# Middle node stage of a two-layer graph network: the VectorE work of a step dealt out to GpSimd, ScalarE and wider instructions

## What was changed

The operands and the results stay the same; who computes them, in what order, and with how many instructions changes.

- GpSimd adds the first bias to the input rows (`xb`, two steps ahead) and the skip bias to the normalized rows (`x1b`), and issues the stores of k, v and of the node rows; SyncE issues the store of q.
- ScalarE normalizes, as x times `rstd` plus `shift` where `shift` is minus the mean times `rstd`, and makes the three bf16 parts of q.
- VectorE empties the three PSUM banks with three instructions instead of nine (`p_w` is one tensor over three banks), and the sum of skip rows and normalized rows comes with one of them.
- In VectorE's program the instructions of step j = s + 1 and those of step s now alternate: behind `den` of step j comes the wait for the matmuls of step s, then `q` of s, `rec` of j, `kv` of s, and so on to `shift` of j. `y`, `mv`, `rstd` and `shift` have three buffers.

```diff
--- before.py
+++ after.py
@@ -856,28 +856,39 @@
 
     agg = st.sb("m_agg", [P, NBLK, NBLK, H, HC])
     xin = st.sb("m_xin", [P, NBLK, NBLK, D])
+    xb = st.sb("m_xb", [P, NBLK, NBLK, D])
     den = st.sb("m_den", [P, NBLK, H])
     rec = st.sb("m_rec", [P, NBLK, H])
     att = st.sb("m_att", [P, NBLK, D])
-    attb = st.sb("m_attb", [P, NBLK, D])
-    y = st.sb("m_y", [P, NBLK, D])
+    y = st.sb("m_y", [P, NBLK, NBLK, D])
+    stats = st.sb("m_stats", [P, NBLK, 6])
+    mv = st.sb("m_mv", [P, NBLK, NBLK, 2])
+    std = st.sb("m_std", [P, NBLK])
+    rstd = st.sb("m_rstd", [P, NBLK, NBLK])
+    shift = st.sb("m_shift", [P, NBLK, NBLK])
     x1t = st.sb("m_x1t", [P, NBLK, P])
+    x1b = st.sb("m_x1b", [P, NBLK, NBLK, D])
     node = st.sb("m_node", [P, NBLK, NBLK, NODE1])
     kv = st.sb("m_kv", [P, NBLK, NBLK, 2 * D])
+    q = st.sb("m_q", [P, NBLK, D])
+    left = [st.sb(f"m_left{i}", [P, NBLK, D]) for i in range(2)]
+    qparts = st.sb("m_qparts", [P, NBLK, NBLK, PARTS, D], BF16)
     p_t = st.ps("m_p_t", [P, NBLK, P])
-    p_w = [st.ps(f"m_p_w{b}", [P, 4 * D]) for b in range(NBLK)]
-    qparts = st.sb("m_qparts", [P, NBLK, NBLK, PARTS, D], BF16)
-    q = st.sb("m_q", [P, NBLK, D])
-    split = Split(nc, st, "m_split", [P, NBLK, D])
-    q_done = st.sem("m_q_done")
-    ln = LayerNorm(nc, st, "m_ln")
+    p_w = st.ps("m_p_w", [P, NBLK, 4 * D])
     loaded = st.ring_sems("m_loaded", NBLK)
-    stored = st.ring_sems("m_stored", NBLK)
-    scaled, den_done, rec_done = st.sem("m_scaled"), st.sem("m_den_done"), st.sem("m_rec_done")
-    att_done, attb_done, y_done = st.sem("m_att_done"), st.sem("m_attb_done"), st.sem("m_y_done")
-    x1_done, t_mm, x1t_done = st.sem("m_x1_done"), st.sem("m_t_mm"), st.sem("m_x1t_done")
-    w_mm, split_done, node_done = st.sem("m_w_mm"), st.sem("m_split_done"), st.sem("m_node_done")
+    stored_n = st.ring_sems("m_stored_n", NBLK)
+    stored_q = st.ring_sems("m_stored_q", NBLK)
+    scaled, passed, sp_passed = st.sem("m_scaled"), st.sem("m_passed"), st.sem("m_sp_passed")
+    xb_done, den_done, rec_done, att_done, y_done = (st.sem("m_" + n) for n in ("xb_done", "den_done", "rec_done", "att_done", "y_done"))
+    stats_done, mv_done, std_done, rstd_done, shift_done = (
+        st.sem("m_" + n) for n in ("stats_done", "mv_done", "std_done", "rstd_done", "shift_done"))
+    x1_done, x1b_done, t_mm, x1t_done, w_mm = (st.sem("m_" + n) for n in ("x1_done", "x1b_done", "t_mm", "x1t_done", "w_mm"))
+    kv_done, node_done, q_done, left_done, part_done = (st.sem("m_" + n) for n in ("kv_done", "node_done", "q_done", "left_done", "part_done"))
     steps = BLOCKS // NBLK
+
+    def over_blocks(row):
+        return row.unsqueeze(1).to_broadcast([P, NBLK, D])
+
     with nc.Block() as block:
 
         @block.sync
@@ -885,10 +896,50 @@
             def step(j, p):
                 if has(j, -NBLK, steps):
                     sp.wait_ge(y_done, j - NBLK + 1)
+                    gate(sp, sp_passed)
                 sp.dma_start(agg[:, p, :, :, :].rearrange("p b h c -> p b (h c)"), step_rows(agg0, j)).then_inc(loaded[p], 16)
                 sp.dma_start(xin[:, p, :, :], step_rows(a["x_rows"], j)).then_inc(loaded[p], 16)
+                if has(j, -2, steps):
+                    o = (p - 2) % NBLK
+                    sp.wait_ge(part_done, PARTS * (j - 1))
+                    gate(sp, sp_passed)
+                    sp.dma_start(step_rows(q_table, j - 2), qparts[:, o, :, :, :].rearrange("p b i c -> p b (i c)")).then_inc(stored_q[o], 16)
 
             over_ring(sp, steps, NBLK, step)
+            for j in range(steps - 2, steps):
+                sp.wait_ge(part_done, PARTS * (j + 1))
+                gate(sp, sp_passed)
+                sp.dma_start(step_rows(q_table, j), qparts[:, j % NBLK, :, :, :].rearrange("p b i c -> p b (i c)")).then_inc(stored_q[j % NBLK], 16)
+            for p in range(NBLK):
+                sp.wait_ge(stored_q[p], laps(steps - NBLK + p, p, NBLK, 16))
+
+        @block.gpsimd
+        def _(pool):
+            def step(s, p):
+                if has(s, 2, steps):
+                    n = (p + 2) % NBLK
+                    pool.wait_ge(loaded[n], laps(s + 2, n, NBLK, 32))
+                    if has(s, -1, steps):
+                        pool.wait_ge(y_done, s)
+                    nc.gpsimd.tensor_tensor(xb[:, n, :, :], xin[:, n, :, :], over_blocks(k.bias0[:, :]), ALU.add).then_inc(xb_done, 1)
+                if has(s, 0, steps):
+                    o = p
+                    pool.wait_ge(x1_done, s + 1)
+                    if has(s, -NBLK, steps):
+                        pool.wait_ge(node_done, s - NBLK + 1)
+                    nc.gpsimd.tensor_tensor(x1b[:, p, :, :], node[:, o, :, D:], over_blocks(k.bcat1[:, 3 * D:]), ALU.add).then_inc(x1b_done, 1)
+                if has(s, -1, steps):
+                    o = (p - 1) % NBLK
+                    pool.wait_ge(kv_done, s)
+                    gate(pool, passed)
+                    pool.dma_start(step_rows(kv_table, s - 1), kv[:, o, :, :]).then_inc(stored_n[o], 16)
+                    pool.wait_ge(node_done, s)
+                    gate(pool, passed)
+                    pool.dma_start(step_rows(node1, s - 1), node[:, o, :, :]).then_inc(stored_n[o], 16)
+
+            staggered(pool, 2, 1, step, steps, NBLK)
+            for p in range(NBLK):
+                pool.wait_ge(stored_n[p], laps(steps - NBLK + p, p, NBLK, 32))
 
         @block.vector
         def _(dve):
@@ -897,84 +948,110 @@
             nc.vector.tensor_scalar(k.bcat1[:, 0:D], k.bcat1[:, 0:D], float(C) ** -0.5, None, ALU.mult).then_inc(scaled, 1)
             dve.wait_ge(scaled, 2)
 
-
             def step(s, p):
-                j, n = s + 1, (p + 1) % NBLK
+                j, n, o = s + 1, (p + 1) % NBLK, p
                 if has(s, 1, steps):
                     dve.wait_ge(loaded[n], laps(j, n, NBLK, 32))
                     nc.vector.tensor_scalar(den[:, :, :], agg[:, n, :, :, C], 1e-16, None, ALU.add).then_inc(den_done, 1)
+                if has(s, 0, steps):
+                    dve.wait_ge(w_mm, s + 1)
+                    nc.vector.tensor_tensor(q[:, :, :], p_w[:, :, 0:D], over_blocks(k.bcat1[:, 0:D]), ALU.add).then_inc(q_done, 1)
+                if has(s, 1, steps):
                     dve.wait_ge(den_done, j + 1)
                     nc.vector.reciprocal(rec[:, :, :], den[:, :, :]).then_inc(rec_done, 1)
+                if has(s, 0, steps):
+                    if has(s, -NBLK, steps):
+                        dve.wait_ge(stored_n[o], laps(s - NBLK, o, NBLK, 32))
+                    nc.vector.tensor_tensor(kv[:, o, :, :], p_w[:, :, D:3 * D],
+                                            k.bcat1[:, D:3 * D].unsqueeze(1).to_broadcast([P, NBLK, 2 * D]), ALU.add).then_inc(kv_done, 1)
+                if has(s, 1, steps):
                     dve.wait_ge(rec_done, j + 1)
                     nc.vector.tensor_tensor(att[:, :, :].rearrange("p b (h c) -> p b h c", h=H), agg[:, n, :, :, 0:C],
                                             rec[:, :, :].unsqueeze(3).to_broadcast([P, NBLK, H, C]), ALU.mult).then_inc(att_done, 1)
+                if has(s, 0, steps):
+                    dve.wait_ge(part_done, PARTS * s + 1)
+                    nc.vector.tensor_tensor(left[0][:, :, :], q[:, :, :], qparts[:, o, :, 0, :], ALU.subtract).then_inc(left_done, 1)
+                if has(s, 1, steps):
                     dve.wait_ge(att_done, j + 1)
-                    nc.vector.tensor_tensor(attb[:, :, :], att[:, :, :], k.bias0[:, :].unsqueeze(1).to_broadcast([P, NBLK, D]), ALU.add).then_inc(attb_done, 1)
-                    dve.wait_ge(attb_done, j + 1)
-                    nc.vector.tensor_tensor(y[:, :, :], attb[:, :, :], xin[:, n, :, :], ALU.add).then_inc(y_done, 1)
+                    dve.wait_ge(xb_done, j + 1)
+                    if has(s, -2, steps):
+                        dve.wait_ge(x1_done, s - 1)
+                    nc.vector.tensor_tensor(y[:, n, :, :], att[:, :, :], xb[:, n, :, :], ALU.add).then_inc(y_done, 1)
+                if has(s, 0, steps):
+                    dve.wait_ge(x1b_done, s + 1)
+                    nc.vector.tensor_tensor(node[:, o, :, 0:D], p_w[:, :, 3 * D:], x1b[:, o, :, :], ALU.add).then_inc(node_done, 1)
+                if has(s, 1, steps):
                     dve.wait_ge(y_done, j + 1)
-                    ln.moments(dve, j, y[:, :, :])
+                    for b in range(NBLK):
+                        last = nc.vector.bn_stats(stats[:, b, :], y[:, n, b, :])
+                    last.then_inc(stats_done, 1)
                 if has(s, 0, steps):
-                    dve.wait_ge(w_mm, s + 1)
+                    dve.wait_ge(part_done, PARTS * s + 2)
+                    nc.vector.tensor_tensor(left[1][:, :, :], left[0][:, :, :], qparts[:, o, :, 1, :], ALU.subtract).then_inc(left_done, 1)
+                if has(s, 1, steps):
+                    dve.wait_ge(stats_done, j + 1)
```

(83 more changed lines are left out.)

## The computation

```python
N, E, D, H = 12500, 400000, 128, 8
# layer 0: sums over edges, divided by the sum of the weights
out0 = (weighted_sum / (denom + 1e-16)).reshape(N, D) + bias0
x1 = layernorm(x + out0)                 # mean, variance, (y - m) / sqrt(v + eps)
# projections that layer 1 needs of every node
q = (x1 @ Wq + bq) / sqrt(16)
k, v = x1 @ Wk + bk, x1 @ Wv + bv
skip = x1 @ Wskip + bskip                # later: conv = agg + skip; layernorm(conv + x1)
```

## The kernel as it stood

| what | value |
|---|---|
| median of 3 runs | 8906.17 us (8901.54 to 8907.07) |
| the profiled execution's own time | 8914.82 us |
| its span | 8913.2 us |
| VectorE busy, 4300 to 4400 us (middle stage) | 92.18 us |
| TensorE busy, the same 100 us | 62.38 us |
| GpSimd busy, the same 100 us | 22.10 us |
| ScalarE busy, the same 100 us | 7.27 us |

### Profiler output for the unedited kernel

How to read it: one execution, slowest core, us unless ns; L and a number is a source line. 1 busy time by engine, 2 the same in 40 slices (tenths; PEclk the granted TensorE clock), 3 DMA queues, 4 the chain that set the end, 5 groups by cost and what they waited for, 6 DMA issues and landing times. The chain is left out here.

```text
span 8913.2 us, 298275 instructions
## 1 busy us (share of the span) xinstructions
PE 6936.4 (78%) x76462; PEld 5933.8 (67%) x77340; DVE 6273.4 (70%) x22076; ACT 3972.3 (45%) x11793; POOL 6109.8 (69%) x6618
## 2 busy tenths in 40 slices
PE   2666666666777777776678888999999999999966
PEld 2555555555666666664257777888888888888854
DVE  4444444444444444446978888999999999999977
ACT  0322322333333333332045555666666666666644
POOL 2777777777777777774267777777777777777600
PEclk6555555555555555555689999999999999999978
DMA  6333333333333333334455666666666666666622
GB/s 191 81 75 74 75 75 75 76 76 76 76 76 77 77 77 78 78 78 98 145 159 169 173 172 172 174 175 176 176 177 179 179 180 180 180 181 180 170 66 59
DMA packets 1219915, 1116.67 MB, mean 125 GB/s; under 512 B 488326, under 2 KB 1054614, under 8 KB 1219084
## 3 DMA queue, kind: packets, MB, share of 16 engines
q0 software_dynamic: 266640, 701.22, 28.6%
q1 hardware_dynamic: 910334, 399.11, 16.5%
q10 hardware_dynamic: 42878, 15.64, 0.7%
HBM read 924.92 MB, written 190.19 MB: 125 GB/s over the span
## 5 line engine op out<-in xcount | busy, mean ns | idle before, releaser
L588 POOL DMA_INDIRECT g_rows<-table,g_index x3136 | 2978.0, 950 | 958.5 <-issue 882.9
L588 POOL DMA_INDIRECT e_rows<-kv_table,e_index x3136 | 2974.5, 949 | 953.4 <-issue 923.2
L675 PE MATMUL g_p_sum<-g_wgt,g_hot_f 128*128 128x136 f32 x7040 | 1918.7, 454 | 105.7 <-DVE g_wgt L759 22.4
L675 PEld LDWEIGHTS g_p_sum<-g_wgt,g_hot_f 128*128 128x128 f32 x7040 | 1637.4, 330 | 336.6 <-DVE g_wgt L759 274.6
L648 ACT CAST g_hot_f<-g_hot 128x512 f32<-128x512 bf16 x880 | 543.8, 618 | 2618.8 <-DVE g_hot L639 2616.3
L656 PE MATMUL g_p_hot<-k_ident_b,g_hot 128*128 128x128 bf16 x3520 | 534.6, 307 | 1158.2 <-DVE g_hot L639 1157.4
L656 PEld LDWEIGHTS g_p_hot<-k_ident_b,g_hot 128*128 128x128 bf16 x3520 | 302.6, 130 | 1232.7 <-DVE g_hot L639 1231.8
L734 DVE TENSOR_TENSOR g_score<-g_rows,g_p_tgt 128x32 f32<-128x32 f32 x880 | 165.8, 188 | 1254.1 <-POOLq L81 853.3
L1250 PE MATMUL e_p_sum<-e_wgt,e_hot_f 128*128 128x136 f32 x7040 | 1013.0, 287 | 2.3 <-DVE e_wgt L1180 2.3
L742 DVE SCALAR_TENSOR_TENSOR g_acc<-g_acc,g_unit,g_p_sum 128x136 f32<-128x136 f32 x880 | 313.0, 356 | 857.1 <-PE g_p_sum L675 836.5
L1250 PEld LDWEIGHTS e_p_sum<-e_wgt,e_hot_f 128*128 128x128 f32 x7040 | 881.5, 191 | 2.6 <-issue 2.6
(11 more groups left out here) (204 smaller groups left out, 14352.4 us busy)
## 6 DMA issues: line engine op xcount, KB each, us to landing
e_attr<-in_attr_t SPq DMA_DIRECT2D x880, 128.0 KB
e_qblk<-q_table SPq DMA_DIRECT2D x880, 96.0 KB
agg<-g_acc SPq DMA_DIRECT2D x880, 68.0 KB
agg<-e_acc SPq DMA_DIRECT2D x880, 68.0 KB
g_rows<-table,g_index POOLq DMA_INDIRECT x3136
e_rows<-kv_table,e_index POOLq DMA_INDIRECT x3136
g_cols<-in_dst_cols SPq DMA_DIRECT2D x880, 2.0 KB
g_tblk<-tgt SPq DMA_DIRECT2D x880, 6.0 KB
```

What stands on the lines that cost most here:

```text
L588: nc.gpsimd.indirect_dma_start(out=self.rows[:, (slot + 1) % RING, t, :], out_offset=None, in_=self.table, in_offset=bass.IndirectOffsetOn ...
L675: last = nc.tensor.matmul(u.p_sum[p % banks][:, :, :].rearrange("p h c -> p (h c)"), u.hot_f[:, p, t, :], u.wgt[:, p, t, :, :].rearrange(" ...
```

## A guess before measuring

The bound was a middle-stage loop in which VectorE and TensorE take turns: its terms sum to about 13.9 us, 3.65 over 10.24; 33 steps make about 120 us, so 9,026 us, range 8,985 to 9,070.

## Timing with the edit

Run time went up by 1.3%.

| | before | after |
|---|---|---|
| median, 4 runs each | 8903.9 us (8901.54 to 8907.07) | 9019.34 us (9018.33 to 9026.31) |
| ratio, 95% interval | | 1.0129 [1.0116, 1.0141] |
| span of the profiled execution | 8913.2 us | 9024.7 us |
| one step of the middle stage | 10.24 us | 13.69 us |

A forecast was written before the change was run, and what follows sets the result against it.

The forecast's parts named there:

- VectorE's lighter load would not help: Middle stage: about a third of VectorE's work goes, but VectorE and TensorE take turns, so each step lengthens by 3.65 us.
- The terms of the sum: Durations along one middle-stage step's loop through TensorE, VectorE and ScalarE, with hand-overs of 0.2, adding to about 13.9 us.
- the three normalizing instructions on ScalarE: Last VectorE-to-ScalarE part of the loop: about 0.85 us, estimated from the 0.48 us copy.
- the matmuls: TensorE's part of the middle-stage loop: 5.43 us, the duration in the kernel before.
- VectorE's stretch from q to the aggregates: Behind the matmul wait: six instructions about 2.85 us, kv 0.9, three statistics about 0.6, rec and aggregates about 0.55.
- root, rstd and shift: After the aggregates: ScalarE's last q part delays the root (0.30), two small VectorE steps follow; about 1.1 us.
- transposes to matmuls: Loop part from the transposes to the next matmuls: 1.47 us, from the kernel before (4319.04 to 4320.51).
- GpSimd's and ScalarE's added work hides: Middle stage: the work added to ScalarE and GpSimd mostly runs beside the loop; no separate size given.
- The strongest case against the forecast: Raised TensorE clock halves matmuls and transposes, loop about 10.6 us; with better VectorE overlap too, near 8,900 us.

## Review

### Why the prediction was right

The prediction was a loss to 9,026 us (8,985 to 9,070), from a step that goes from 10.24 to 13.9 us in 33 steps. The kernel took 9019.34 us and the step shown 13.69 us (mean of the stage 13.70).

**The main cause is the order of VectorE's program.** In the changed kernel only `den` of the next step stands ahead of VectorE's wait for the matmuls, so y, the moments and the normalizing begin when the matmuls have ended, and the next matmuls can't begin until they are done. VectorE waited 226.0 us for TensorE in 29 steps, where it had waited 9.0 us in 31 steps before. Two runs show it from both sides. The kernel before, with nothing but that wait moved up behind `den`, took 9005.31 us beside 8905.65: the order alone costs 100 us, where the whole change cost 115. The changed kernel with its division of work, but the next step's work ahead of the wait again, took 8868.24 us, 37 us less than the kernel before. In that run the normalizing stands ahead of the wait too, which it did not in the kernel before, so the 37 us belong to the division of work and the earlier normalizing together.

**That VectorE's lighter load would not help** was right. It was busy 92.18 of 100 us before and 36.48 after, and the time went up. How far the load falls was put too low: about a third of VectorE's work was said to go, and by these shares it fell from 9.44 to 4.99 us a step, by nearly half. The sum did not use that. The Trainium skill ("Perfetto Trace Analysis", section "Identifying the Most-Contended Engine") says to optimize the engine with the highest occupancy first. The trace agrees that this was VectorE. That relieving it pays by itself no run shows alone: the run of 8868.24 us relieved it and also moved the normalizing ahead of the wait. The changed kernel shows that a lower occupancy bought by taking turns pays nothing.

**The terms of the sum** were right in total, and the two largest errors nearly cancel, which is luck. The prediction gave the three normalizing instructions on ScalarE 0.85 us, by estimate from a copy; they took 1.26 us, with 0.17 us of hand-over before them. It gave the matmuls the 5.43 us of the kernel before; they took 4.94 until VectorE read them, since TensorE's clock rose in the last pass. VectorE's stretch from q to the aggregates, put at 4.9 us, took 4.72; root, rstd and shift, put at 1.1, took 0.92; transposes to matmuls, put at 1.47, took 1.62. Had the matmuls kept the 5.46 us that they took in the kernel before until VectorE read them, the step would have been about 14.2 us and the time about 9,036 us, by estimate from these rows, still inside the range.

**That GpSimd's and ScalarE's added work hides** held for GpSimd, whose two adds of 0.98 us ran while VectorE was idle. It did not hold wholly for ScalarE, whose normalizing lies in the loop: with it back on VectorE that part of the loop became 0.73 us shorter. The time was 9010.99 us, a ratio to the kernel before of 1.0117 [1.01, 1.0133] against 1.0129 [1.0116, 1.0141], 8 us less and not the 24 us that 33 steps of 0.73 us would make, because in most steps the matmuls took longer there at the lower clock (5.50 us against 4.94 in the steps compared).

**The strongest case against the forecast**, a clock that rises for the whole of the matmuls and takes the step to 10.6 us, did not come. The clock rose to the full rate, but so late that it was worth 0.5 us of a step.

What limits the run with the next step's work ahead of the wait, at a mean of 9.02 us a step, was not tried further. Its trace shows 39.2 us of waiting for GpSimd's second add in 200 us, a wait that neither kernel had.

### What to carry to other kernels

In an engine's program, what stands behind a wait is behind it, whether it needs the thing waited for or not: before interleaving two steps to hide dependencies within an engine, follow the loop through all engines, and keep ahead of the wait what the other engine's next turn needs. An engine at 92% may be full because it overlaps well; look for what its idle time would be spent waiting for before taking work from it. A change of division and a change of order are best measured apart, and each beside both states of the other, as they need not add up: here the order of the changed kernel cost 100 us with the old division of work and 151 us with the new one (9019.34 against 8868.24 us, where the normalizing moved as well). The same question holds inside every engine: in the run of 8868.24 us, GpSimd's second add, which VectorE waited for, stood behind a first add that nobody waited for yet.

### What the runs showed of the hardware that was not expected

TensorE's clock gave back part of a loss. In the step shown of the changed kernel, the granted clock was 0.50, 1.2 GHz, from 4313.0 to 4317.0; then it rose, to 0.69 and 1.00 (2.4 GHz) in the last two half microseconds, and the six passes took 4.94 us until they were read, against 5.46 us before (4310.27 to 4315.73). In the kernel before, the clock rose only as the passes ended: 0.75 from 4315.2 to 4315.8, then 1.00 to 4317.0, while TensorE did nothing, and 0.50 again for the transposes from 4319.0. With the normalizing on VectorE, which let TensorE start 0.7 us sooner after the aggregates, the clock of the step shown stayed at 0.50 and 0.55 to the end, and the same passes took 5.50 us. So a saving of 0.73 us ahead of the matmuls came out as 0.18 us of that step, and as 0.39 us of the mean step (13.31 against 13.70), since in three of 33 steps there the passes took only 4.23 to 4.27 us. What sets the point at which the clock rises was not tried.

VectorE's first `den` of the stage, 24 elements that took a median of 0.179 us, took 1.00 us once, where GpSimd's first add of 0.99 us started 0.03 us ahead of it. The timeline of the changed kernel:

```profile
4154.01 0.99 POOL L924 TENSOR_TENSOR m_xb<-m_xin,k_bias 128x384 f32<-128x384 f32 x1 [18.50 <-DMA m_xin<-in_x_rows]
4154.04 1.00 DVE L955 TENSOR_SCALAR m_den<-m_agg 128x24 f32<-128x24 f32 x1 [2.98 <-DMA m_xin<-in_x_rows]
```

The Trainium skill ("GPSIMD Engine Reference", section "Specifications") says that the two engines share their SBUF interfaces and that GpSimd contends with some kinds of VectorE instructions. This line fits that if `den` is an instruction of such a kind, which no run here shows; it is one instance that no run isolated, and in the step shown of the changed kernel the two did not meet (GpSimd's adds from 4313.64 to 4315.57, VectorE idle from 4310.17 to 4318.04).
